# Graph kernel: dense work arrays in PSUM, one dense step fewer per pass, sources normalised later, void pointers spread

**Trace summary.** The page is one execution under the profiler, slowest core; times in us unless marked ns, Lnnn a source line. Parts: engine busy times, 40 slices in busy tenths (PEclk is TensorE's granted clock), DMA queues, the critical chain, the costliest instruction groups (busy, mean ns, idle before and its releaser), DMA issues.

```text
span 2944.2 us, 22962 instructions
## 1 busy us (share of the span) xinstructions
PE 981.1 (33%) x5708; PEld 695.9 (24%) x5708; DVE 1694.3 (58%) x3388; ACT 470.0 (16%) x917; POOL 1996.3 (68%) x1964
## 2 busy tenths in 40 slices
PE   0530000011172667777743234323311104333331
PEld 0430000011172444444422122222201102222221
DVE  4100000255573587878878778878788856555554
ACT  0210000000052333333211112111111110000000
POOL 4777777777603777777447775777577746777775
PEclk9975555555586777777755555555555557666665
DMA  5940000111112111111027684458577820000000
GB/s 116 257 150 11 2 2 2 11 14 14 12 25 52 36 39 40 39 38 32 20 32 60 59 51 60 60 59 48 54 42 34 42 18 7 7 7 7 7 7 7
DMA packets 186234, 116.40 MB, mean 40 GB/s; under 512 B 135201, under 2 KB 165746, under 8 KB 186161
## 3 DMA queue, kind: packets, MB, share of 16 engines
q0 software_dynamic: 62720, 24.55, 19.6%
q1 hardware_dynamic: 123441, 91.04, 10.8%
HBM read 71.94 MB, written 48.78 MB: 41 GB/s over the span
## 4 chain that ended last, share of the span: by engine, by line
POOL 40%; DVE 20%; issue 19%; PE 8%; DVEq 7%; DMA 3%; ACT 2%; SPq 1%; POOLq 0%; PEld 0%; PEldq 0%; ACTq 0%
POOL Z L398 16%; POOL P L398 15%; DVEq L657 6%; POOL aug L423 6%; PE bank L1159 4%; POOL out L453 3%; DVE msg L943 3%; PE bank L1134 2%; DVE ysum L890 2%; DVE Z L909 1%; DVE turned_ L771 1%; DVE wide L936 1%; DVE yc L893 1%; DVE yvar L896 1%; ACT turned_ L497 1%
## 5 line engine op out<-in xcount | busy, mean ns | idle before, releaser
L398 POOL DMA_INDIRECT P<-tab_o,i_safe x392 | 419.0, 1069 | 169.0 <-issue 127.1
L936 DVE TENSOR_TENSOR wide<-bank,ca 128x512 f32<-128x512 f32 (+1 forms) x392 | 211.8, 571 | 302.2 <-PE bank L1159 281.5
L398 POOL DMA_INDIRECT Z<-tab_b,i_ptr x196 | 201.8, 1030 | 188.4 <-DMA tab_b<-Z 124.2
L398 POOL DMA_INDIRECT P<-tab_r,i_safe x196 | 210.4, 1074 | 129.5 <-DMA tab_r<-Z 65.9
L398 POOL DMA_INDIRECT Z<-tab_o,i_ptr x196 | 201.3, 1027 | 94.9 <-issue 57.3
L827 DVE TENSOR_TENSOR sw<-scal,Z 128x14 f32 (+1 forms) x14 | 2.6, 187 | 456.7 <-DMA Z<-aug,i_src 456.7
L1134 PE MATMUL bank<-idn,Z 128*64 128x128 f32 (+1 forms) x392 | 88.3, 417 | 524.3 <-DMA Z<-tab_o,i_ptr 348.1
L398 POOL DMA_INDIRECT Z<-x,i_dst x196 | 186.4, 951 | 93.6 <-issue 62.7
L453 POOL DMA_INDIRECT out<-P,i_out x196 | 191.7, 978 | 82.1 <-issue 60.1
L398 POOL DMA_INDIRECT Z<-aug,i_src x196 | 199.2, 1017 | 63.1 <-issue 61.2
L1120 PE MATMUL bank<-wide 128*32 128x33 f32 x784 | 45.6, 244 | 579.3 <-DVE wide L845 579.3
(11 more groups left out here) (205 smaller groups left out, 2707.8 us busy)
## 6 DMA issues: line engine op xcount, KB each, us to landing
aug<-wide SPq DMA_DIRECT2D x31, 450.0 KB, 4.2
dx<-x SPq DMA_DIRECT2D x40, 320.0 KB, 5.1
out<-wide SPq DMA_DIRECT2D x40, 320.0 KB, 3.9
wide<-x SPq DMA_DIRECT2D x31, 400.0 KB
wide<-etype SPq DMA_DIRECT2D x13, 896.0 KB
tab_o<-P SPq DMA_DIRECT2D x28, 224.0 KB, 4.1
P<-tab_o,i_safe POOLq DMA_INDIRECT x392, 4.7
Z<-x,i_dst POOLq DMA_INDIRECT x196
```

The lines of the kernel that those rows point to most:

```text
L398: nc.gpsimd.indirect_dma_start(to(t), None, table, bass.IndirectOffsetOnAxis(ap=index[:, c, t:t + 1], axis=0), bounds_check=limit, oob_is_ ...
L936: v.tensor_tensor(view(t)[:, t % 2], xb(t)[:, 0:D * n].rearrange("p (f n) -> p f n", n=n), ca[:, t, 0:n].unsqueeze(1).broadcast_to([128, D ...
```

**Timings so far.**

| stage | window, us | DVE busy | ACT busy | PE busy | POOL busy | DMA share |
|---|---|---|---|---|---|---|
| O1 | 1502 to 1800 | 236.99 | 56.43 | 104.03 | 210.41 | 0.70 |
| O2 | 1800 to 2100 | 239.28 | 56.25 | 100.10 | 214.49 | 0.58 |
| O3 | 2100 to 2402 | 251.38 | 55.06 | 43.77 | 204.51 | 0.67 |
| H | 2402 to 2944 | 272.40 | 40.56 | 174.83 | 392.96 | 0.04 |

**Computes.**

```
x = LN(x + relu(batchnorm(gcn_conv(x))))       # stages A, B
x = LN(x + relu(relational_attention(x)))      # stage R; nonzero only at nodes that are a target
x = LN(x + propagate(x))                       # stages O1, O2, O3
x = LN(x + tensor_product(x))                  # stage H; zero at nodes that are no target

def propagate(y):                              # ALPHA = 0.9
    out = y
    for _ in range(3):
        agg = segment_sum(norm[:, None] * out[row], col, n)
        out = clip(ALPHA * agg + (1 - ALPHA) * y, 0, 1)
    return out

def layernorm(x):
    m = mean(x, axis=-1); v = var(x, axis=-1)
    return (x - m) / sqrt(v + 1e-5)
```

**Change tried.** The dense steps' arrays `dy` and `dc` (now `da`, `db`) move from SBUF to two PSUM tensors of 1024 columns. A pass's last pair has no dense step any more in O1 and O2; O3 has three lone ones ahead of its pairs instead of one. R and O3 normalise only the target half. The source half gets both its normalisations in new `own_*` parts: two pairs' ahead of O3's pairs, the others' in H, two pairs ahead of use, and a pair's gather in H waits for them. A void pointer's `i_safe` becomes the edge's own row in the table. The diff, cut to its core:

```diff
@@ -45,16 +45,16 @@
...
-DFIRST = {"O1": 0, "O2": 2 + PAIRS, "O3": 4 + 2 * PAIRS}
+DFIRST = {"O1": 0, "O2": 1 + PAIRS, "O3": 2 + 2 * PAIRS}
...
-DALONE = {"O1": 2, "O2": 2, "O3": 1}
+DALONE = {"O1": 2, "O2": 2, "O3": 3}
...
-assert DSTRIDE + DSHIFT <= 128 * DK and 5 * DW <= WIDE and DW > 512 and CHUNKS == 2 * RING * ROUNDS and LEFT * STATK == N - STATS * 128 * STATK
+assert DSTRIDE + DSHIFT <= 128 * DK and DW > 512 and CHUNKS == 2 * RING * ROUNDS and LEFT * STATK == N - STATS * 128 * STATK
...
@@ -114,7 +114,7 @@
...
-        dxt, dy, dc, dq, do_ = (wide[:, k * DW:(k + 1) * DW] for k in range(5))
+        dxt, dq, do_ = (wide[:, k * DW:(k + 1) * DW] for k in range(3))
...
@@ -137,6 +137,7 @@
...
+        own_c, own_q, own_x, own_y = (wide2[:, PAIR + k * PT * D:PAIR + (k + 1) * PT * D].rearrange("p (t f) -> p t f", f=D) for k in range(4))
...
@@ -176,7 +177,10 @@
...
-        bank = [ctx.enter_context(nc.psum_tensor(f"bank{i}", [128, 512], fp32)) for i in range(8)]
+        bank = [ctx.enter_context(nc.psum_tensor(f"bank{i}", [128, 512], fp32)) for i in range(4)]
+        wide_banks = [ctx.enter_context(nc.psum_tensor(f"banks{i}", [128, 1024], fp32)) for i in range(2)]
+        bank += [t[:, 512 * h:512 * (h + 1)] for t in wide_banks for h in range(2)]
+        da, db = (t[:, 0:DW] for t in wide_banks)
...
@@ -235,6 +241,8 @@
             if name == "O3":
                 return (DFIRST[name] + DALONE[name] + r,) if j == 0 else ()
+            if last(c + 1):
+                return ()
             return (DFIRST[name] + DALONE[name] + c,)
         def dense_alone(name):
...
@@ -455,6 +463,7 @@
...
+                pool.wait_ge(own_set, c + 1)
...
@@ -571,12 +580,10 @@
...
-                    hold(act, centered["R"], 2 * c)
-                    copy(yh[:, :, 0], chunk(Z, c, SRC, DST)).then_inc(source_set, 1)
...
-                    root("R", c)
+                    root("R", c, PT)
...
@@ -598,27 +605,39 @@
...
-                nc.scalar.activation(dq, dy, ACT.Relu, scale=1.0 - ALPHA).then_inc(d_relu, 1)
+                nc.scalar.activation(dq, da, ACT.Relu, scale=1.0 - ALPHA).then_inc(d_relu, 1)
...
-                nc.scalar.activation(dy, dq, ACT.Square).then_inc(d_q2, 1)
+                nc.scalar.activation(dq, da, ACT.Square).then_inc(d_q2, 1)
...
-            def relu(c):
-
-                hold(act, relu_used, c)
-                nc.scalar.activation(ob[:, :, :], chunk(Z, c, SRC, DST), ACT.Relu, scale=1.0 - ALPHA).then_inc(relu_set, 1)
+            def own_first(c):
+
+                hold(act, own_c1, c + 1)
+                nc.scalar.activation(own_q, own_c, ACT.Square).then_inc(own_q1, 1)
+                hold(act, own_v1, c + 1)
+                nc.scalar.activation(own_std[:, :], own_var[:, :], ACT.Sqrt, bias=eps[:, 0:1], scale=1.0 / D).then_inc(own_s1, 1)
+                hold(act, own_x2, c + 1)
+                nc.scalar.activation(own_q, own_x, ACT.Relu, scale=1.0 - ALPHA).then_inc(own_relu, 1)
+
+            def own_second(c):
+                hold(act, own_c2, c + 1)
+                nc.scalar.activation(own_q, own_c, ACT.Square).then_inc(own_q2, 1)
+                hold(act, own_v2, c + 1)
+                nc.scalar.activation(own_std[:, :], own_var[:, :], ACT.Sqrt, bias=eps[:, 0:1], scale=1.0 / D).then_inc(own_s2, 1)
...
-                if name == "O3":
-                    relu(0)
...
+                if name == "O3":
+                    for c in range(RING):
+                        own_first(c)
+                        own_second(c)
...
@@ -627,9 +646,7 @@
...
-                            if not last(c + 1):
-                                relu(c + 1)
-                            root(name, c)
+                            root(name, c, PT)
...
@@ -642,6 +659,9 @@
...
+                    if not last(c + RING):
+                        own_first(c + RING)
+                        own_second(c + RING)
...
@@ -827,12 +847,15 @@
...
-                    v.tensor_scalar(col(i_safe, c), extra(c, 0), float(ROWS * BLOCK - 1), None, ALU.min)
+                    v.tensor_scalar(lost[:, 0], extra(c, 0), float(ROWS * BLOCK - 1), None, ALU.is_gt)
+                    v.tensor_tensor(lost[:, 1], trow[:, at(c), :, 0].rearrange("p c t -> p (c t)"), extra(c, 0), ALU.subtract)
...
+                    v.tensor_tensor(lost[:, 0], lost[:, 0], lost[:, 1], ALU.mult)
...
+                    v.tensor_tensor(col(i_safe, c), lost[:, 0], extra(c, 0), ALU.add)
...
@@ -966,10 +989,9 @@
                     sum_runs(c)
                     v.tensor_tensor(agg[:, :, :], agg[:, :, :], cur[:, j], ALU.add)
                     settle()
-                    v.scalar_tensor_tensor(yh[:, :, 1], agg[:, :, :], 0.0, chunk(Z, c, DST), ALU.max, ALU.add)
-                    settle()
-                    hold(dve, source_set, c + 1)
-                    layer_norm("R", c, both(c)).then_inc(stored["R"], 1)
+                    v.scalar_tensor_tensor(y[:, 0:PT], agg[:, :, :], 0.0, chunk(Z, c, DST), ALU.max, ALU.add)
+                    settle()
+                    layer_norm("R", c, chunk(Z, c, DST), PT).then_inc(stored["R"], 1)
                     settle()
             rounds(dve, r_round)
@@ -980,12 +1002,12 @@
             def dense_first(k):
                 hold(dve, d_prod, k + 1)
-                v.scalar_tensor_tensor(dy[:, 0:512], bank[2][:, :], 0.0, dx[:, 0:512], ALU.max, ALU.add)
-                v.scalar_tensor_tensor(dy[:, 512:], bank[3][:, 0:DW - 512], 0.0, dx[:, 512:], ALU.max, ALU.add).then_inc(d_y, 1)
-                settle()
-                v.tensor_reduce(dsum[:, :], groups(dy), AX.X, ALU.add)
-                settle()
-                v.scalar_tensor_tensor(groups(dc), over(dsum[:, :]), 1.0 / D, groups(dy), ALU.mult, ALU.subtract).then_inc(d_c1, 1)
+                v.scalar_tensor_tensor(da[:, 0:512], bank[2][:, :], 0.0, dx[:, 0:512], ALU.max, ALU.add)
+                v.scalar_tensor_tensor(da[:, 512:], bank[3][:, 0:DW - 512], 0.0, dx[:, 512:], ALU.max, ALU.add).then_inc(d_y, 1)
+                settle()
+                v.tensor_reduce(dsum[:, :], groups(da), AX.X, ALU.add)
+                settle()
+                v.scalar_tensor_tensor(groups(db), over(dsum[:, :]), 1.0 / D, groups(da), ALU.mult, ALU.subtract).then_inc(d_c1, 1)
             def dense_spread1(k):
                 hold(dve, d_q1, k + 1)
...
@@ -995,26 +1017,60 @@
...
-                v.scalar_tensor_tensor(groups(dy), groups(dc), -1.0, over(dr[:, :]), ALU.mult, ALU.mult).then_inc(d_x2, 1)
+                v.scalar_tensor_tensor(groups(da), groups(db), -1.0, over(dr[:, :]), ALU.mult, ALU.mult).then_inc(d_x2, 1)
...
-                v.scalar_tensor_tensor(dc, dq, 1.0, dy, ALU.min, ALU.add)
-                settle()
-                v.tensor_reduce(dsum[:, :], groups(dc), AX.X, ALU.add)
-                settle()
-                v.scalar_tensor_tensor(groups(dq), over(dsum[:, :]), 1.0 / D, groups(dc), ALU.mult, ALU.subtract).then_inc(d_c2, 1)
+                v.scalar_tensor_tensor(db, dq, 1.0, da, ALU.min, ALU.add)
+                settle()
+                v.tensor_reduce(dsum[:, :], groups(db), AX.X, ALU.add)
+                settle()
+                v.scalar_tensor_tensor(groups(da), over(dsum[:, :]), 1.0 / D, groups(db), ALU.mult, ALU.subtract).then_inc(d_c2, 1)
...
-                v.tensor_reduce(dvar[:, :], groups(dy), AX.X, ALU.add).then_inc(d_v2, 1)
+                v.tensor_reduce(dvar[:, :], groups(dq), AX.X, ALU.add).then_inc(d_v2, 1)
...
-                v.scalar_tensor_tensor(groups(do_), groups(dq), -1.0, over(dr[:, :]), ALU.mult, ALU.mult).then_inc(d_set, 1)
+                v.scalar_tensor_tensor(groups(do_), groups(da), -1.0, over(dr[:, :]), ALU.mult, ALU.mult).then_inc(d_set, 1)
+
+            def own_start(c):
+
+                v.tensor_reduce(own_sum[:, :], chunk(Z, c, SRC, DST), AX.X, ALU.add)
+                settle()
+                v.scalar_tensor_tensor(own_c, over(own_sum[:, :]), 1.0 / D, chunk(Z, c, SRC, DST), ALU.mult, ALU.subtract).then_inc(own_c1, 1)
+
+            def own_spread1(c):
+                hold(dve, own_q1, c + 1)
+                v.tensor_reduce(own_var[:, :], own_q, AX.X, ALU.add).then_inc(own_v1, 1)
+
+            def own_norm1(c):
+                hold(dve, own_s1, c + 1)
+                v.reciprocal(own_r[:, :], own_std[:, :])
+                settle()
+                v.scalar_tensor_tensor(own_x, own_c, -1.0, over(own_r[:, :]), ALU.mult, ALU.mult).then_inc(own_x2, 1)
+
+            def own_again(c):
+                hold(dve, own_relu, c + 1)
+                v.scalar_tensor_tensor(own_y, own_q, 1.0, own_x, ALU.min, ALU.add)
+                settle()
+                v.tensor_reduce(own_sum[:, :], own_y, AX.X, ALU.add)
+                settle()
+                v.scalar_tensor_tensor(own_c, over(own_sum[:, :]), 1.0 / D, own_y, ALU.mult, ALU.subtract).then_inc(own_c2, 1)
+
+            def own_spread2(c):
+                hold(dve, own_q2, c + 1)
```

(47 more changed lines are left out.)

**Forecast.** VectorE was taken to pace R, and GpSimd's gathers O1, O2, H and, after the change, O3. Sum: 2941 - 25 (R) - 26 (O1, O2) - 10 (O3) + 6 (H) = 2886 us, range 2855 to 2913.

**Effect.** Run time went down by 1.8%.

The kernel took 2890.14 us (2888.84 to 2894.71) against 2942.16 us before, a ratio of 0.9824 with a 95% interval of 0.9813 to 0.9835: 52 us less. The profiled execution has a span of 2892.9 us, 51.3 less than before.

The account below looks back on a forecast made before the run.

Parts of the forecast that it names:

- R, forecast -25 us: Stage R (953 to 1502 us): VectorE sets the pace; normalising only the target half saves 2.0 us a pair over 14 pairs.
- O1 and O2, forecast -26: Propagation passes O1 and O2: GpSimd issues gathers without waiting, VectorE sets only the tail; 13 us saved in each.
- The term of PSUM operands that take pressure off SBUF: O1 and O2: dense operands in PSUM ease VectorE's pressure on SBUF and speed the gathers, perhaps 5 us a stage.
- 3 us of landing at a stage's end: O1 and O2: with void pointers no longer all reading one row, the last gather's landing, 6.21 us, becomes 3 us lower.
- The dense step missing from the last pair: O1 and O2: the 13.3 us tail from the last gather's landing to the store loses about 5 us.
- O3, forecast -10: Pass O3: VectorE's 19.75 us a pair shrinks but starts later, so GpSimd's 19.5 us a pair takes over; 10 us saved.
- The forecast's own VectorE terms, 14 times 2.9 less 30: O3: VectorE loses about 2.9 us of each pair but starts some 30 us later.
- H, forecast +6: Stage H (2402 to 2944): moved work adds about 6 us a pair on VectorE, slack just used up; 6 us lost.
- The forecast's way to the other side: H's addition overruns the slack, some 80 us lost; PSUM and pointers give nothing; 2965 us; slower given 0.03.

**Why the prediction was right in its time and wrong in its parts.**

**Main cause.** The kernel became 52 us faster because two limits on GpSimd's gathers in the propagation passes O1 and O2 went together. GpSimd issued a gather in 1.07 us on average while VectorE's dense steps read two SBUF operands, and in 0.98 us once their arrays lay in PSUM; and void pointers that all read the table's last row kept the DMA engines 0.7 busy in O1, against 0.21 spread. These two parts together, without the rest of the change, took the old kernel from 2977.4 to 2904.8 us, a ratio of 0.9761; the PSUM arrays alone made the old kernel 2.2% slower (3038.7 against 2977.4 us), since faster issue met transfers that then landed in 11.2 us; letting the void pointers read one row again in the new kernel cost 93 us, putting the arrays back into SBUF 48 us. Spread pointers without PSUM arrays were tried only with the rest of the change in place: 2938.5 us against 2943.7 before. In that run O1 and O2 took 575.5 us against 593.5 before, 18.0 less, and the dense steps missing from their last pairs were worth 17.8 when put back into the new kernel. So, as far as this tells, the spread pointers gain next to nothing without the PSUM arrays, and are what lets the PSUM gain through. Whether they help because the rows differ, or also because neighbouring edges now read neighbouring rows, was not separated.

**R, forecast -25 us, measured about -1: wrong.** The failed step was that VectorE, busy 420 of 549 us, sets the pace of R. VectorE did lose 27.7 us, and all of it became waiting: GpSimd issues 28 gathers a pair, 1.01 us each with 0.30 us between two, 37.2 us a pair. Busy share chose the wrong engine; the engine that waited for nothing between its gathers was the pacer. With 2.1 us a pair given back to VectorE there, the kernel took 2894.8 us, not the 2919 that a pace set by VectorE would give.

**O1 and O2, forecast -26, measured -61: right mechanism, wrong size.** The term of PSUM operands that take pressure off SBUF was put at 5 us a stage; undoing it alone cost 17.9 and 25.0 us. It was sized from what the average might lose without asking which gathers were the slow ones: with the arrays in SBUF 54 of O1's 196 gathers took 1.43 us on average, the others 0.95, and in the new kernel only 9 took over 1.15. The spread pointers were credited only with 3 us of landing at a stage's end. That sees the shared row as a delay; the runs show a limit on throughput, little felt as long as GpSimd was slow as well. The dense step missing from the last pair gave 7.4 and 10.4 us, where 5 were forecast.

**O3, forecast -10, measured -1: wrong.** The step that failed was that GpSimd, at 19.5 us a pair, would take over as pacer. GpSimd's gathers sped up to 18.0 us a pair and were done 51 us before the next stage could start, and VectorE went on pacing the stage. Its first message step (the weighing of a pair's gathered rows) came 56.1 us into the stage, 34.0 later than before where 30 were forecast, and its pairs came every 17.7 us instead of 20.2, a saving of 2.5 a pair where 2.9 were forecast: some 35 us saved against 34 lost. The forecast's own VectorE terms, 14 times 2.9 less 30, would also have given 11, so both sizes were off a little as well. With one lone dense step there instead of three, O3 took 279.6 us instead of 302.9. So taking the last pair's dense step from O1 and O2 and laying it at O3's head cost 5.5 us net.

**H, forecast +6, measured +12: the right side, too small.** The addition did not break the pace: GpSimd waits for VectorE's rows at the first and the last pair, 16.2 and 12.4 us. All its waits for VectorE in H are 28.9 us, against 24.1 before; 196 gathers at 1.056 instead of 1.027 us are 5.6 more, and the time between issues 2.0 more, together 12.4. All five kernels with the moved normalisations had H between 550.7 and 553.8 us, the three without them between 540.8 and 542.4. No pair of runs on one chip differs in the moved work alone; across two chips, kernels that do differ in it alone had H at 550.7 and 541.8 us, and O3 at 279.6 with the work moved and 300.7 without, so the move as a whole paid.

The time was near 2886 us by luck: R, O3 and H together were 39 us too hopeful and O1 and O2 35 us too cautious. The forecast's way to the other side does not add up as it stands: R's 25, O3's 10 and the missing dense steps' 10 us taken off 2941 and 80 added give 2976 us, not 2965. It did not come about, as H lost 12 us.

**What to carry to other kernels.**

Name the pacer of a stage by who never waits, not by who is busiest: in R GpSimd was busy 0.76 of the time from its first gather to its last, less than VectorE's 0.77 of the stage, but its idle time was hardly more than the 0.30 us between two gathers, so it was full. Beside a stream of indirect DMAs, count VectorE operations with two SBUF inputs, since moving one input to PSUM cost VectorE nothing here and took up to 0.5 us off a gather issued beside it. Indices that stand for "nothing" should point to different rows, and of two limits in series the second is to be lifted first or with the other: lifting GpSimd's alone made this kernel 2.2% slower.

**What the runs showed of the hardware.**

The same packets and bytes of GpSimd's queue (62720 packets, 24.55 MB) took 19.6% of the 16 DMA engines' span with one shared row, 24.5% with the shared row and faster issue in the new kernel, and 5.3% with rows spread. Worked out from the sizes, (1 - 1/100,000) to the power 25,000, or 78%, of the nodes are no target, so, with sources drawn evenly, most pointers of O1 to O3 met in that row (an estimate). The delay reaches everything beside it: dense loads of 320 KB landed in 5.1 us before, 3.0 after and 8.8 with the new kernel's pointers on one row again. Pushing such a queue harder lowered its yield: O1 took 295 us with gathers of 1.07 us and 314 and 332 us with gathers of 0.98, on two chips, and O1 to O3 together took 897.5 us with the slower gathers and 929.6 and 988.1 with the faster ones. The new kernel's O2 with one row is the exception, 295.1 us against 298.1 before, but it has a dense step fewer, which was worth 10.4 us. The kernel before itself took 2943.7 us on one chip and 2977.4 on the other, where the kernel with PSUM arrays and spread pointers alone had a span of 2896.4 us, close to the 2892.9 of the whole change; whether it is the shared row whose cost differs between chips was not measured.
